# GpSimd takes over the centring and scaling of five key positions and the inverse roots of two routing batches

## What was changed

For the steps with 5 to 9 key positions (`s` from 4 to 8) VectorE still reduces maxima and sums and makes reciprocals; the subtraction of the maxima and the multiplication by the reciprocals go to GpSimd, with semaphores `maximal` and `inverted` there and `centred` and `probs_ready` back. For routing batches 0 and 1 VectorE makes the bit-trick guess, and GpSimd the three Newton steps and the shift, as 14 instructions of which each but the last is followed by a wait for its own semaphore. In GpSimd's program the roots of batch 0 stand between the subtraction and the scaling of step 8, and the roots of batch 1 stand behind the scatter of batch 0. `choose` waits for the roots of its batch.

```diff
--- before.py
+++ after.py
@@ -539,7 +539,20 @@
 
             BATCH = [(0, 12), (12, 20), (20, 24), (24, 28), (28, 32)]
             BATCHES = len(BATCH)
-            factored = sm("factored")
+            factored, maximal = sm("factored"), sm("maximal")
+            BY_POOL = range(4, 9)
+
+            inverted = sm("inverted")
+
+            def scale_exponentials(engine, s):
+                n = s + 1
+                engine.tensor_tensor(sc[s % 4][:, :, 0:n, :], sc[s % 4][:, :, 0:n, :], bcast(den[:, :, :], 2, n),
+                                     ALU.mult).then_inc(probs_ready, 1)
+
+            def subtract_maxima(engine, s):
+                n = s + 1
+                engine.tensor_tensor(sc[s % 4][:, :, 0:n, :], sc[s % 4][:, :, 0:n, :], bcast(mx[:, :, :], 2, n),
+                                     ALU.subtract).then_inc(centred, 1)
             shift2 = tiny[3]
             ln2_own, choice_own, placed = sm("ln2_own"), sm("choice_own"), sm("placed")
             z2_ready, picked_ready, rows_ps, rows_copied, scattered, gap, gap_exp = (sm(n) for n in (
@@ -556,8 +569,24 @@
                 if i in steps:
                     do(steps.index(i))
 
+            ROOTS_BY_POOL = (0, 1)
+            root_guessed, pool_own = sm("root_guessed"), sm("pool_own")
+
+            def find_roots(chain, m):
+                pool, (a, b) = chain.engine, BATCH[m]
+                y, ve, t, u = r0[:, a:b], variances[:, 0, a:b], newton[:, 0, a:b], newton[:, 1, a:b]
+                pool.wait_ge(root_guessed, m + 1)
+                for _ in range(3):
+                    chain(pool.tensor_tensor(t, y, y, ALU.mult))
+                    chain(pool.tensor_tensor(t, t, ve, ALU.mult))
+                    chain(pool.tensor_scalar(u, t, -0.5, 1.5, ALU.mult, ALU.add))
+                    chain(pool.tensor_tensor(y, u, y, ALU.mult))
+                chain(pool.tensor_tensor(t, mean_var[:, a:b, 0], y, ALU.mult))
+                pool.tensor_scalar(shift2[:, a:b], t, -1.0, None, ALU.mult).then_inc(factored, 1)
+
             def choose(chain, m):
                 dve, (a, b) = chain.engine, BATCH[m]
+                dve.wait_ge(factored, m + 1)
                 lg, marked = logits[:, a:b, :], marked_of[:, a:b, :]
                 chain(dve.tensor_tensor(lg, H2[:, a:b, D:HW], bcast(r0[:, a:b], 2, E), ALU.mult))
                 chain(dve.tensor_tensor(lg, lg, bcast(logit_shift, 1, b - a), ALU.add))
@@ -603,19 +632,25 @@
                 def centre(s):
                     n = s + 1
                     dve.wait_ge(sc_ready, first[s] + n_groups[s])
-                    chain(dve.tensor_reduce(mx[:, :, :], sc[s % 4][:, :, 0:n, :].rearrange("p a t h -> p a h t"),
-                                            AX.X, ALU.max))
-                    dve.tensor_tensor(sc[s % 4][:, :, 0:n, :], sc[s % 4][:, :, 0:n, :], bcast(mx[:, :, :], 2, n),
-                                      ALU.subtract).then_inc(centred, 1)
+                    if s - 1 in BY_POOL:
+                        dve.wait_ge(centred, s)
+                    dve.tensor_reduce(mx[:, :, :], sc[s % 4][:, :, 0:n, :].rearrange("p a t h -> p a h t"),
+                                      AX.X, ALU.max).then_inc(maximal, 1)
+                    if s not in BY_POOL:
+                        dve.wait_ge(maximal, s + 1)
+                        subtract_maxima(dve, s)
 
                 def normalise(s):
                     n = s + 1
                     dve.wait_ge(exped, s + 1)
+                    if s - 1 in BY_POOL:
+                        dve.wait_ge(probs_ready, s)
                     chain(dve.tensor_reduce(den[:, :, :], sc[s % 4][:, :, 0:n, :].rearrange("p a t h -> p a h t"),
                                             AX.X, ALU.add))
-                    chain(dve.reciprocal(den[:, :, :], den[:, :, :]))
-                    dve.tensor_tensor(sc[s % 4][:, :, 0:n, :], sc[s % 4][:, :, 0:n, :], bcast(den[:, :, :], 2, n),
-                                      ALU.mult).then_inc(probs_ready, 1)
+                    dve.reciprocal(den[:, :, :], den[:, :, :]).then_inc(inverted, 1)
+                    if s not in BY_POOL:
+                        dve.wait_ge(inverted, s + 1)
+                        scale_exponentials(dve, s)
 
                 def pv_product(s, a):
                     n = s + 1
@@ -644,6 +679,10 @@
                     ln2_chain(ins)
                     ve = variances[:, 0, a:b]
                     ln2_chain(dve.tensor_scalar(ve, mean_var[:, a:b, 1], EPS, None, ALU.add))
+                    if m in ROOTS_BY_POOL:
+                        dve.tensor_scalar(r0[:, a:b].bitcast(I32), ve.bitcast(I32), -0.5, float(0x5F3759DF),
+                                          ALU.mult, ALU.add).then_inc(root_guessed, 1)
+                        return
                     inverse_sqrt(ln2_chain, r0[:, a:b], ve, newton[:, 0, a:b])
                     dve.scalar_tensor_tensor(shift2[:, a:b], mean_var[:, a:b, 0], -1.0, r0[:, a:b],
                                              ALU.mult, ALU.mult)\
@@ -761,6 +800,19 @@
                 rank(BATCHES - 1)
 
             def route_gpsimd(pool):
+                chain = Chain(pool, pool_own)
+                for i in range(BY_POOL[0], BY_POOL[-1] + 2):
+                    if i in BY_POOL:
+                        pool.wait_ge(maximal, i + 1)
+                        subtract_maxima(pool, i)
+                    if i == NORM[0] - 1:
+                        find_roots(chain, 0)
+                    if i - 1 in BY_POOL:
+                        pool.wait_ge(inverted, i)
+                        if i in BY_POOL:
+                            pool.wait_ge(centred, i + 1)
+                        scale_exponentials(pool, i - 1)
+                        pool.wait_ge(probs_ready, i)
                 pool.wait_ge(queue_clean[half], 16)
                 for m in range(BATCHES):
                     pool.wait_ge(placed, m + 1)
@@ -772,6 +824,8 @@
                                 queue, bass.IndirectOffsetOnAxis(ap=put_at[:, j, k:k + 1], axis=0),
                                 Z2[:, j, :], None, bounds_check=E * CAP - 1, oob_is_err=False)\
                                 .then_inc(scattered, 16)
+                    if m + 1 in ROOTS_BY_POOL:
+                        find_roots(chain, m + 1)
 
                 if not last:
                     pool.wait_ge(prod_ready, S)
```

## The computation

```python
def _L0_ffn_ref(hidden_states, ...):          # S = 16, B = 256, H = 128
    ln1 = _ln(hidden_states, ln1_weight, ln1_bias)
    ...                                        # q, k, v of 16 heads
    scores = jnp.einsum('sbhd,tbhd->bhst', q, k) / jnp.sqrt(jnp.float32(HEAD_DIM))
    attn = jax.nn.softmax(jnp.where(causal[None, None], scores, NEG), axis=-1)
    attn_out = jnp.einsum('bhst,tbhd->sbhd', attn, v).reshape(S, B, H)
    hidden_after_attn = hidden_states + attn_out @ proj_weight.T
    x = _ln(hidden_after_attn, ln2_weight, ln2_bias).reshape(-1, H)
    probs = jax.nn.softmax(x @ router_weight, axis=-1)
    top_p, top_i = jax.lax.top_k(probs, TOP_K)
    ...                                        # rank within the expert, capacity, expert MLP, weighted sum
    return hidden_after_attn + moe.reshape(S, B, H)

x = x + 0.5 * _L0_ffn_ref(_layernorm(x), ...)
x = x + _L0_attn_ref(_layernorm(x), ...)
x = x + 0.5 * _L0_ffn_ref(_layernorm(x), ...)
```

## Where the time went without the edit

| what | value |
|---|---|
| time, median of 3 runs | 1091.28 us (1089.9 to 1091.58) |
| time of the profiled execution | 1094.52 us |
| its span in the trace | 1092.8 us |
| busy: PE / DVE / ACT / POOL | 847.3 / 800.5 / 428.2 / 441.3 us |
| indirect DMAs of the routing (L771), 128 of them on POOL | 168.6 us, 1317 ns each |

### Its profile

How to read it: one execution, slowest core, us unless ns; L and a number is a source line. 1 busy time by engine, 2 the same in 40 slices (tenths; PEclk the granted TensorE clock), 3 DMA queues, 4 the chain that set the end, 5 groups by cost and what they waited for, 6 DMA issues and landing times. The chain is left out here.

```text
span 1092.8 us, 22038 instructions
## 1 busy us (share of the span) xinstructions
PE 847.3 (78%) x6765; PEld 653.0 (60%) x6765; DVE 800.5 (73%) x2464; ACT 428.2 (39%) x802; POOL 441.3 (40%) x502
## 2 busy tenths in 40 slices
PE   5777756459999957799999999687675635999990
PEld 3444445349999924466666666444444534999990
DVE  6599999625555689788888887469999962555564
ACT  4543332212222256755555556463433221222220
POOL 2000667745544513333333334100066873555451
PEclk9888787669999979789999999898878766999996
DMA  9699011023322243622122110000001102332226
GB/s 199 94 254 252 25 37 55 21 56 94 99 73 71 67 154 103 187 61 61 60 59 59 50 51 22 2 0 1 1 26 35 48 17 60 90 98 64 71 66 230
DMA packets 116882, 83.95 MB, mean 77 GB/s; under 512 B 18286, under 2 KB 106070, under 8 KB 115280
## 3 DMA queue, kind: packets, MB, share of 16 engines
q1 hardware_dynamic: 104736, 66.35, 24.2%
q0 software_dynamic: 9216, 12.40, 3.6%
q10 hardware_dynamic: 2864, 4.40, 1.1%
HBM read 42.74 MB, written 46.73 MB: 82 GB/s over the span
## 5 line engine op out<-in xcount | busy, mean ns | idle before, releaser
L771 POOL DMA_INDIRECT queue<-Z,put_at x128 | 168.6, 1317 | 265.8 <-issue 141.2
L1029 POOL DMA_INDIRECT answers<-prodQ,answer_at x160 | 156.0, 975 | 164.0 <-DVE prodQ L1002 117.4
L961 ACT ACTIVATE prodQ<-pair 128x1024 f32<-128x1024 f32 x80 | 81.9, 1024 | 252.9 <-PE pair L923 252.9
L923 PE MATMUL pair<-prodQ 128*128 128x256 f32 x640 | 155.0, 386 | 2.8 <-DVE prodQ L970 2.8
L1202 DVE TENSOR_REDUCE kT<-bank 128x3 f32<-128x384 f32 x256 | 135.1, 553 | 29.9 <-PE bank L1194 22.5
L933 PE MATMUL bank<-prodQ 128*128 128x128 f32 x1280 | 155.7, 275 | 0.0
L933 PEld LDWEIGHTS bank<-prodQ 128*128 128x128 f32 x1280 | 149.2, 192 | 0.1
L970 DVE TENSOR_SCALAR prodQ<-bank,lnp 128x256 f32<-128x256 f32 x80 | 43.5, 544 | 130.0 <-PE bank L912 130.0
L1553 POOL TENSOR_SCALAR_AFFINE_SELECT prodV<-prodV 128x512 f32<-128x512 f32 x128 | 81.5, 637 | 141.2 <-ACT prodV L1678 141.0
L923 PEld LDWEIGHTS pair<-prodQ 128*128 128x128 f32 x640 | 117.6, 194 | 17.2 <-DVE prodQ L970 2.1
L1678 ACT ACTIVATE prodV<-pair 128x768 f32<-128x768 f32 x128 | 103.4, 810 | 56.2 <-PE pair L1580 55.8
(11 more groups left out here) (229 smaller groups left out, 1707.5 us busy)
## 6 DMA issues: line engine op xcount, KB each, us to landing
queue<-blank SPq DMA_DIRECT2D x2, 5280.0 KB, 35.9
prodQ<-queue SPq DMA_DIRECT2D x80, 132.0 KB, 2.5
answers<-blank SPq DMA_DIRECT2D x2, 4096.0 KB, 29.8
prodQ<-in_L_ffn_moe_w_dram SPq DMA_DIRECT2D x32, 256.0 KB, 3.1
prodQ<-q_parts SPq DMA_DIRECT2D x33, 128.0 KB
V<-answers SPq DMA_DIRECT2D x16, 256.0 KB, 7.0
prodQ<-k_parts SPq DMA_DIRECT2D x22, 128.0 KB
answers<-prodQ,answer_at POOLq DMA_INDIRECT x160, 2.2
```

Source lines behind the costliest of these rows:

```text
L771: pool.indirect_dma_start(queue, bass.IndirectOffsetOnAxis(ap=put_at[:, j, k:k + 1], axis=0), Z2[:, j, :], None, bounds_check=E * CAP - 1, ...
L923: ins = pe.matmul(st_ps[b][:, :, :].rearrange("p a c -> p (a c)")[:, f * CH:(f + 1) * CH], w1s[u][:, f * P:(f + 1) * P], xeT[b], start=Tru ...
L961: act.activation(hidden[q % 2].rearrange("p a b -> p (a b)"), st_ps[q % 2][:, :, :].rearrange("p a c -> p (a c)"), ACT.Gelu).then_inc(h_re ...
L1029: pool.indirect_dma_start(answers, bass.IndirectOffsetOnAxis(ap=answer_at[q % NCH][:, a:a + 1], axis=0), ye[q % 2][:, a * D:(a + 1) * D], ...
```

## Timing with the edit

New time over old: 1.0095, so slower.

The changed kernel takes 1103.56 us (median of four runs, 1102.13 to 1104.23) against 1091.43 us: 1.0095 times as long by the ratio on record, with a 95% interval from 1.0079 to 1.0111. That ratio stands for 10.4 us; the plain difference of these two medians is 12.1 us, and against 25 later runs of the kernel before (median 1092.49 us) it is 11.1 us. So the loss is 10 to 12 us.

The account below looks back on a forecast made before the run. VectorE was taken to bound the routing, with batch 1's choice now waiting for GpSimd's roots. Per layer 4.2 - 4.3 + 4.6 = 4.5 us later, 9 us in both layers, gave 1100 us, range 1094 to 1106.

Parts of the forecast that it names:

- The main cause: Routing: batch 1's roots behind batch 0's 24 indirect DMAs; VectorE idles about 10 us, choice 4.5 us later per layer.
- No slack downstream: Routing after batch 1's choice: one VectorE chain to the last placement takes none of the delay back, 9 us in both layers.
- The roots' chain on GpSimd: Roots of a batch on GpSimd: 14 small instructions with semaphore waits, 0.33 us each, 4.6 us.
- The gain ahead of the scatter: Routing before batch 0's scatter: ten elementwise instructions leave VectorE, about 0.43 us each; scatter begins 4.3 us earlier per layer.
- The sum: Choice of batch 1, per layer: 4.2 - 4.3 + 4.6 = 4.5 us later than before.
- The way to a faster kernel that the prediction named: Batch 0's scatter at 0.97 instead of 1.32 us per instruction, 8.4 us less; kernel about 1083 us; faster had chance 0.04.

## Looking back

### Why the prediction was right, and which term was off

The prediction was slower by about 9 us, 1100 us; the kernel took 1103.56 us, slower by 10 to 12 us (10.4 us by the ratio on record, 12.1 us by the two medians).

**The main cause, as forecast.** The change put the inverse roots of routing batch 1 behind the 24 indirect DMAs that scatter batch 0 in GpSimd's program, and GpSimd kept to that order: it began the roots at 156.44 us, behind the last of these DMAs, though the guess that they start from was made at 146.0 us. VectorE can't choose experts for batch 1 before it has the roots. It stood idle for 9.42 us in each layer (about 10 us had been forecast), released by the last of the root instructions, and started the choice at 160.43 us of the first layer instead of 155.43 us. With the same roots moved behind the 18th indirect DMA, and nothing else altered, the wait was 2.42 us and the kernel took 1090.66 us, 12.9 us less than the changed kernel and 0.15% less than the kernel before (interval 0.04 to 0.26%). With these roots given back to VectorE, and the rest of the change kept, it took 1091.05 us; with these roots alone on GpSimd, behind the scatter, 1111.32 us, 1.8% slower than before.

**No slack downstream: right.** The prediction said that the chain on VectorE behind the choice would take the whole delay to the end of the routing. The first layer's last indirect DMA started at 231.01 us instead of 225.92 us, 5.1 us later, for a choice that was 5.0 us later. The path is not quite the one named, which ran on VectorE up to the last placement: in the changed kernel VectorE had the last batch placed at 218.7 us, and GpSimd came to it at 222.07 us only, since it was busy with the batch ahead. What passed the delay on was the placement of the last batch but one, 5.1 us later than before (211.06 instead of 205.98 us), and 16 indirect DMAs in a row behind it.

**The roots' chain on GpSimd: 4.6 us forecast, 4.0 us measured**, from the end of batch 0's last indirect DMA (156.42 us) to VectorE's choice. Fourteen instructions follow each other at about 0.29 us, where the forecast had 0.33 us.

**The gain ahead of the scatter: this term was mis-sized.** The prediction let the scatter of batch 0 start 4.3 us earlier per layer, for ten instructions taken off VectorE, and counted nothing for waits and nothing for the roots of batch 0. The ten instructions did free 4.3 us, counted in the two traces from the start of the instruction ahead of each to the start of the one behind it. But the scatter started only 2.5 us earlier (113.57 us instead of 116.03 us). Three waits of VectorE for GpSimd's late multiplications cost 1.45 us (0.41, 0.48 and 0.56 us). The roots of batch 0 freed 1.9 us on VectorE and were paid with a wait of 2.10 us, and the first instruction of the choice of batch 0 took 0.83 us instead of 0.25 us, beside a multiplication that GpSimd had begun 0.07 us before it. Then 4.3 - 1.45 + 1.9 - 2.1 - 0.6 = 2.05 us, against 2.3 us measured once the two traces are lined up (the routing began 0.2 us earlier after the change).

**The sum, with what was measured.** 4.2 us by which the choice already preceded the scatter's end, less 2.5 us of an earlier start, less 0.8 us because the scatter itself was shorter (42.85 instead of 43.63 us), plus 4.0 us of roots: 4.9 us per layer, where the prediction had 4.5 us. Luck has a part in how close this is: a gain that was forecast 1.8 us too large was made up by 0.8 us of a shorter scatter and 0.6 us of a quicker chain of roots, and neither of these was forecast. From the first query-key product of 128x1536 to the last indirect DMA, the routing part of a layer, the two layers together grew by 10.9 us.

**The way to a faster kernel that the prediction named** was a scatter at 0.97 us per indirect DMA throughout. It did not come: its long instructions (3.50, 3.50 and 4.50 us at the 4th, 9th and 14th) stayed at their places.

**Why GpSimd's multiplications were late.** In the trace one of 128x256 that started 0.17 us behind a 3.29 us product on VectorE took 3.72 us and ended 0.60 us behind that product, while one of 128x288 that started as VectorE waited took 0.79 us. The Trainium skill, "SBUF — State Buffer", section "Who interferes with whom", says that a VectorE instruction with two SBUF inputs contends with a GpSimd instruction that reads SBUF, that their shared ports are an exclusive lock, and that the order of issue decides which of the two blocks. This case's trace agrees both ways: 3.72 us on GpSimd where VectorE came first, 0.83 instead of 0.25 us on VectorE where GpSimd came first.

**What stays open.** In the three kernels without the misplaced roots (moved into the middle of the scatter, given back to VectorE, or all roots on VectorE and only the subtractions and multiplications of the steps on GpSimd) the routing part is 3.4 to 5.4 us shorter than before in both layers together, yet the medians are only 0 to 1.8 us lower. With only the steps' instructions on GpSimd the trace shows where about 5 us went in one execution: in both layers TensorE was still at 1.2 GHz for the experts' second group of pair matmuls, 3.78 us instead of 1.99 us. The stretch between the two routing parts took 518.3 us, against 515.7 and 513.8 us in two executions of the kernel before, and that behind the second 187.2 us instead of 184.4. In a second execution of that kernel it was so in one layer only, and the time was 1090.79 us. In two executions of the kernel before it was so in none. Why the clock rises later there was not settled.

The mean granted clock of all executions points the same way, but not in every kernel. Of 25 executions of the kernel before, the six quickest (1089.5 to 1090.7 us) had a mean granted clock of 0.887 or 0.888 and the six slowest (1094.2 to 1095.2 us) 0.878 to 0.881; the median was 0.884, and 0.8785 with only the steps' instructions on GpSimd. With the roots of batch 1 given back to VectorE, however, the three slowest executions (1094.8 to 1095.4 us) had 0.881 to 0.883 and the quickest (1087.6 us) 0.876, so there the spread has another cause, which is not known. With the roots in the middle of the scatter the second group took 1.99 us in both layers, and the profiled span was 1087.3 us, against 1092.8 and 1090.2 us of two executions of the kernel before. Its routing part gained 3.4 us and its median 1.8 us; 0.4 us of that difference lies outside the span. The time of an execution exceeds its span by 2.1 us in the three kernels with the roots of batch 1 on GpSimd and by 1.7 us in the others; why is not shown.

### What to carry to other kernels

Before work goes to an idle engine, look at what stands ahead of it in that engine's program when its input becomes ready: GpSimd had less to do than VectorE, but 24 indirect DMAs, 43 us in one piece, stood in front of a 4 us chain on which the busiest engine waited. If such work has to go there, cut the long piece at the point where the input arrives; moving one call was worth 12.9 us here. And count an elementwise instruction on GpSimd beside VectorE by when VectorE's neighbouring two-input instruction ends, not by its own length: here 128x256 took 3.72 us beside such a product, and 128x288 took 0.79 us as VectorE waited.

### What the runs showed of the hardware

- GpSimd's elementwise instruction of 128x288 took 0.79 us when it began as VectorE waited, VectorE's of the same shape 0.46 us before the change. The Trainium skill, "GPSIMD Engine Reference", section "Key points", puts VectorE at about twice GpSimd's speed for elementwise work; the ratio here is 1.7.
- Begun 0.17 us behind a VectorE product of 3.29 us, the same kind of instruction, of 128x256, took 3.72 us.
- The time from TensorE's first expert matmul to the 2.4 GHz level differs between executions of one kernel: with only the subtractions and multiplications of the steps on GpSimd, the experts' second group of pair matmuls in the second layer took 3.78 us in one execution and 1.99 us in another. The Trainium skill, "TensorE: Matmul & The Clock Gate", Part 1, calls the point of the rise run-variable; the two traces agree.
